# Second attention: the products of the values' and the output's weights are made in the preparation

## The diff under test

The eight products move from the first four units into the preparation, on three PSUM tiles of their own. ScalarE copies each one out twice, to `nw[0]` (fp32r) and to `made_nw` (fp32, in SBUF). VectorE makes the lower parts from `made_nw`, four in each of the first two units, with no wait before each. The product of the values' bias stays in unit 3, and TensorE's wait for all lower parts moves from unit 4 to unit 5. The tiles `pT` are allocated earlier, so that they take the room of the preparation's tiles.

```diff
+            made_nw = sb("a1_made_nw", [P, KD, NH, D], F32, r)
+            psN = [ps(f"a1_psN{i}", [P, KD, D], F32, r) for i in range(3)]
 # the preparation, TensorE
                     pe.wait_ge(o_in, 16)
+                    for h in range(NH):
+                        if h % 2 == 0:
+                            pe.wait_ge(s["v_done"], h // 2 + 1)
+                        at_least(pe, s["n_out"], h - 2)
+                        for a in range(KD):
+                            ins = pe.matmul(psN[h % 3][:, a, :], vT[:, h, a * P:(a + 1) * P], rawo[:, h, :], start=True, stop=True)
+                        ins.then_inc(s["n_done"], 1)
 # the preparation, ScalarE
+                    for h in range(NH):
+                        act.wait_ge(s["n_done"], h + 1)
+                        act.activation(nw[0][:, :, h, :], psN[h % 3][:], ACT.Copy)
+                        act.activation(made_nw[:, :, h, :], psN[h % 3][:], ACT.Copy).then_inc(s["n_out"], 1)
 # the units
-        PER_UNIT = 2
+        PER_UNIT = 4
 # TensorE
-                def product(h):
-                    at_least(pe, s["n_lo"], h - 2)
-                    for a in range(KD):
-                        ins = pe.matmul(psN[h % 3][:, a, :], vT[:, h, a * P:(a + 1) * P], rawo[:, h, :], start=True, stop=True)
-                    ins.then_inc(s["n_done"], 1)
-                    pe.wait_ge(s["n_lo"], NH - 2)
-                    if n * PER_UNIT < NH:
-                        product(n * PER_UNIT)
-                    if n * PER_UNIT < NH:
-                        product(n * PER_UNIT + 1)
-                    if n == NH // PER_UNIT - 1:
+                    if n == LAG_U - 1:
                         values_bias()
-                    if n == NH // PER_UNIT:
+                    if n == LAG_Y:
                         pe.wait_ge(s["n_lo"], NH)
 # ScalarE
-                def product(h):
-                    act.wait_ge(s["n_done"], h + 1)
-                    act.activation(nw[0][:, :, h, :], psN[h % 3], ACT.Copy).then_inc(s["n_hi"], 1)
 # VectorE
-                def product(h):
-                    dve.wait_ge(s["n_hi"], h + 1)
-                    dve.tensor_tensor(nw[1][:, :, h, :], psN[h % 3], nw[0][:, :, h, :].bitcast(F32), ALU.subtract)\
+                def lower_product(h):
+                    dve.tensor_tensor(nw[1][:, :, h, :], made_nw[:, :, h, :], nw[0][:, :, h, :].bitcast(F32), ALU.subtract)\
                        .then_inc(s["n_lo"], 1)
                     if n < NU:
                         queries(n)
                     if n * PER_UNIT < NH:
-                        product(n * PER_UNIT + 1)
-                    if n == NH // PER_UNIT - 1:
+                        for h in range(n * PER_UNIT, (n + 1) * PER_UNIT):
+                            lower_product(h)
+                    if n == LAG_U - 1:
                         sum_bias()
```

More of the change, by code:

```diff
@@ L1276, in attention_1 @@
             bvw = sb("a1_bvw", [P, NH, P], F32, r)
+            made_nw = sb("a1_made_nw", [P, KD, NH, D], F32, r)
+            psN = [ps(f"a1_psN{i}", [P, KD, D], F32, r) for i in range(3)]
             psW = [ps(f"a1_psW{i}", [P, 2, D], F32, r) for i in range(2)]
-            names = "q_hi k_hi steps combined stats_done v_turned v_done centred normed".split()
+            names = "q_hi k_hi steps combined stats_done v_turned v_done n_done n_out centred normed".split()
             s = {n: sem(f"a1w_{n}", r) for n in names}
@@ L1344, in attention_1 @@
             kvT[i] = [sb(f"a1_kvT{n}{i}", [P, KD, 2, 2, P], F32R, c) for n in ("hi", "lo")]
+            if i == 1:
+                pT = [[sb(f"a1_pT{n}{i}", [P, 2, 2, 2, P], F32R, c) for n in ("hi", "lo")] for i in range(2)]
         zeros = sb("a1_zeros", [P, D // 2], F32, c)
@@ L1348, in attention_1 @@
         probs = [sb(f"a1_probs{i}", [P, 2, 2 * P], F32, c) for i in range(2)]
-        pT = [[sb(f"a1_pT{n}{i}", [P, 2, 2, 2, P], F32R, c) for n in ("hi", "lo")] for i in range(2)]
         u = [[sb(f"a1_u{n}{i}", [P, KD, 2 * P], F32R, c) for n in ("hi", "lo")] for i in range(2)]
@@ L1361, in attention_1 @@
                  "exp_done rsum_done p_done t_done pt_hi pt_lo u_done u_hi u_lo y_done x_done const_done zeroed w1_in w2_in w_hi "
-                 "m1_in m1_const stats_done chain combined entered links bv_wide n_done n_hi n_lo b_done b_sum").split()
+                 "m1_in m1_const stats_done chain combined entered links bv_wide n_lo b_done b_sum").split()
         s = {n: sem(f"a1_{n}", c) for n in names}
-        psN = [t[:] for t in psU] + [psY[:]]
         psB = psY[:, 0, :]
-        PER_UNIT = 2
+        PER_UNIT = 4
         rawo = begun["weights"]["o"]
```

## The computation

```python
xn = _layernorm(x, gamma_media, beta_media)
ln = _layernorm(latents, gamma_lat, beta_lat)
q = ln @ Wq + bq
kv = jnp.concatenate([xn, ln], axis=1) @ Wkv + bkv
k, v = jnp.split(kv, 2, axis=-1)
q, k, v = (to_heads(q), to_heads(k), to_heads(v))
attn = jax.nn.softmax(jnp.einsum('bhid,bhjd->bhij', q * DH ** (-0.5), k), axis=-1)
out = jnp.einsum('bhij,bhjd->bhid', attn, v)
return out.transpose(0, 2, 1, 3).reshape(b, -1, INNER) @ Wo + bo
```

## Where the time went without the edit

| | |
|---|---|
| median of 3 runs | 1100.98 us (1098.83 to 1102.03) |
| the profiled execution's own time | 1100.82 us |
| its span in the profile | 1099.1 us |
| mean granted TensorE clock | 0.944 |
| TensorE busy | 963.2 us (88%) |
| VectorE busy | 771.1 us (70%) |
| ScalarE busy | 609.0 us (55%) |
| GpSimd busy | 238.3 us (22%) |

### One profiled run, no edit

How to read it: one execution, slowest core, us unless ns; L and a number is a source line. 1 busy time by engine, 2 the same in 40 slices (tenths; PEclk the granted TensorE clock), 3 DMA queues, 4 the chain that set the end, 5 groups by cost and what they waited for, 6 DMA issues and landing times. The chain is left out here.

```text
span 1099.1 us, 23002 instructions
## 1 busy us (share of the span) xinstructions
PE 963.2 (88%) x8426; PEld 900.8 (82%) x8426; DVE 771.1 (70%) x1924; ACT 609.0 (55%) x1452; POOL 238.3 (22%) x307
## 2 busy tenths in 40 slices
PE   4799999877798388999999999999979899899992
PEld 3687887667687367989999999999979799899992
DVE  5777777568486657878676777776676777566655
ACT  2576666347597354555555555555547345476660
POOL 3434342204200341010101010000000000556732
PEclk9899999878898778999999999999998999999996
DMA  8421111001355220000000000003006000435417
GB/s 259 127 86 60 40 59 41 1 1 49 115 174 121 68 64 1 20 1 21 1 21 5 17 20 1 20 1 97 1 1 193 1 1 1 109 118 163 143 55 259
DMA packets 66030, 69.70 MB, mean 63 GB/s; under 512 B 14336, under 2 KB 56832, under 8 KB 65792
## 3 DMA queue, kind: packets, MB, share of 16 engines
q1 hardware_dynamic: 59424, 53.28, 16.0%
q0 software_dynamic: 5376, 14.69, 4.5%
q10 hardware_dynamic: 1120, 0.27, 0.2%
HBM read 46.20 MB, written 22.02 MB: 62 GB/s over the span
## 5 line engine op out<-in xcount | busy, mean ns | idle before, releaser
L1426 PE MATMUL a_psK<-a_kvThi,a_wk 128*128 128x512 f32 x256 | 98.1, 424 | 1.9 <-DVE a_kvTlo L1644 1.4
L307 POOL TENSOR_SCALAR t_neg<-t_raw,t_nthr 128x256 bf16<-128x256 f32 (+1 forms) x54 | 60.8, 1141 | 110.3 <-DVE t_nthr L498 110.3
L1485 PE MATMUL a_psY<-a_nwhi,a_uhi 128*128 128x256 f32 x256 | 73.8, 288 | 5.1 <-DVE a_ulo L1677 5.1
L1556 ACT ACTIVATE a_probs<-a_psS,a_softmax 128x256 f32<-128x256 f32 x128 | 59.6, 471 | 31.8 <-DVE a_softmax L1659 31.8
L1466 PE MATMUL a_psU<-a_pThi,a_tokhi 128*128 128x256 f32 x256 | 72.4, 283 | 0.0
L1466 PE MATMUL a_psU<-a_pTlo,a_tokhi 128*128 128x256 f32 x256 | 72.4, 283 | 0.0
L1466 PE MATMUL a_psU<-a_pThi,a_toklo 128*128 128x256 f32 x256 | 72.4, 283 | 0.0
L1485 PE MATMUL a_psY<-a_nwlo,a_uhi 128*128 128x256 f32 x256 | 72.3, 282 | 0.0
L1485 PE MATMUL a_psY<-a_nwhi,a_ulo 128*128 128x256 f32 x256 | 72.2, 282 | 0.0
L1546 ACT ACTIVATE a_khi<-a_psK,a_bk 128x512 fp32r<-128x512 f32 x64 | 44.1, 689 | 50.3 <-PE a_psK L1426 50.3
L1617 POOL TENSOR_TENSOR a_toklo<-a_kv,a_tokhi 128x512 fp32r<-128x512 f32 x16 | 22.1, 1382 | 229.4 <-ACT a_tokhi L1541 229.4
(11 more groups left out here) (388 smaller groups left out, 3210.9 us busy)
## 6 DMA issues: line engine op xcount, KB each, us to landing
t_raw<-in_L_ffn_expert_w SPq DMA_DIRECT2D x16, 512.0 KB, 3.9
f_raw<-in_fc_T SPq DMA_DIRECT2D x16, 512.0 KB, 4.4
m_results<-a_zeros SPq DMA_DIRECT2D x8, 512.0 KB, 3.5
m_sorted<-m_zeros SPq DMA_DIRECT2D x1, 3072.0 KB, 12.7
e_xin<-m_sorted SPq DMA_DIRECT2D x24, 128.0 KB, 2.4
m_expert_out<-e_y SPq DMA_DIRECT2D x24, 128.0 KB, 1.7
a_rawkv<-in_L_xattn_Wkv SPq DMA_DIRECT2D x2, 1024.0 KB, 5.9
m_n<-in_sh_T SPq DMA_DIRECT2D x2, 1024.0 KB, 7.7
```

What stands on the lines that cost most here:

```text
L307: ins = pool.tensor_scalar(neg[:, own], raw[h % NRAW][:, own], nthr[h % 2][:, n:n + 1], None, ALU.is_lt)
L1426: ins = pe.matmul(psK[:].rearrange("p b t -> p (b t)"), wk[x][:, a, h * DH:(h + 1) * DH], kvT[pair % 2][y][:, a, :, :, :].rearrange("p b m ...
L1485: ins = pe.matmul(psY[:, b, :], u[ch % 2][x][:, f, hh * P:(hh + 1) * P], nw[y][:, f, 2 * j + hh, :], start=first, stop=last, skip_group_ch ...
L1556: act.activation(probs[n % 2][:, b, :], psS[n % 2][:, b, :], ACT.Exp, bias=nmax[:, n % NM, b:b + 1], accum_out=sums[:, n % NM, b:b + 1]).t ...
```

## Expected

The prediction took TensorE and VectorE to bound the first units together, and VectorE alone after the change. Its terms, -4.5 - 1.2 + 0.4 = -5.3 us, took 1100.98 to about 1095.7 us, range 1091.5 to 1100.5 us.

## On the chip

The edit saved 0.71% of the run time.

| | before | after |
|---|---|---|
| median, 11 runs each | 1101.1 us (1098.83 to 1104.4) | 1093.52 us (1091.86 to 1096.5) |
| ratio | | 0.9929, 95% interval 0.9914 to 0.9945 |
| span of the profiled execution | 1099.1 us | 1091.8 us |
| mean granted TensorE clock | 0.944 | 0.952 |
| TensorE busy | 963.2 us | 960.8 us |

The kernel became 7.6 us faster; the interval runs from 6.1 to 9.5 us. I had forecast 5.3 us.

The account below looks back on a forecast made before the run.

Parts of the forecast that it names:

- only VectorE's gaps would come back: First units: of the products' time taken off TensorE, only VectorE's gaps return, 4 to 5 us, entered as -4.5 us.
- the 8.9 us of products: First units: TensorE time of the eight products taken off there, priced as 1.68 + 7 x 1.03 us.
- VectorE alone: First units after the change: VectorE is the only bound, since its eight subtractions of about 0.6 us each stay.
- TensorE might keep its clock through a shorter stop: Restart at 420.86, four transposes in 1.09 us: a shorter stop may keep the clock, another 1 to 1.5 us.
- the preparation would end 0.4 us later: Preparation: last copy ends at about 386.9, 0.4 us after VectorE's end, so the barrier moves by 0.4 us.
- The way to the other side: Slow products end the preparation 3.7 us later, bunched subtractions hold up unit 1's keys; nothing won in units, 1104.5 us.

## Afterwards

### Why the prediction was right about the direction and too small in size

The main cause: in the kernel before, VectorE's list set the pace of the first units. The change took 5.1 us of waits for copies out of that list, so that TensorE could restart after its longest stop, in unit 3, 4.6 us earlier, and TensorE's stop before the restart shrank from 4.29 to 1.65 us, after which the clock stayed at 2.4 GHz and the next matmuls took 3.3 instead of 5.9 us. The stretch in which the second attention's pipeline fills, from the first key matmul (`psK`) to the first `psU` matmul, fell from 34.9 to 27.7 us.

Other kernels size the parts. Keeping TensorE busy through its stop in the kernel before, with nothing else changed, brought the stretch to 31.9 us, 3.0 us less: 2.6 us of it are the clock behind the stop, and 0.3 us lie ahead of the edit, where the first product ran slowly for a shorter time. The changed kernel with the matmuls of the products also done at their old places took 30.4 us (30.3 us in a second trace): a further 1.5 us, which is 2.8 us won in unit 3, where VectorE no longer waits for copies, less 1.3 us lost before it. Without those matmuls it took 27.7 us (27.4 us again): the last 2.7 to 3.0 us, from TensorE's freed time. The order of this split is mine; the parts overlap, and in another order they would be sized otherwise.

Where the gain lies does not depend on that order. The first three units (0 to 2) take 16.0 us before and 15.8 us after. VectorE's 2.7 us of waits for copies are gone there, but it now makes all eight lower parts in them instead of four, at about 0.6 us each, and the four more use up what is won. Unit 3, up to TensorE's restart, falls from 13.0 to 8.6 us. In the kernel before VectorE made the other four lower parts in it and waited 2.4 us for copies, together 4.8 us; in the kernel after it has neither and waits 0.4 us for another copy. That is an estimate of 4.4 us, and 4.4 us were measured. The rest, 2.6 us, is the clock behind the restart. The other parts of the change were not tested by themselves; by the profile TensorE waits for no lower part of the products within this stretch, before or after.

- **That only VectorE's gaps would come back of the 8.9 us of products, 4 to 5 us (taken as 4.5).** The size was right, and so, in the main, was the reason. TensorE's restart after the stop came at 420.86 us before and 416.93 us after, in an execution that began the units 0.6 us later: 4.6 us earlier. That VectorE led before the change is shown: leaving its lower parts out of the kernel before, with TensorE's load kept, shortened the stretch by 6.1 us and the kernel to 1093.87 us. After the change its trace shows VectorE waiting 0.7 us in the stretch once the first keys are there. But TensorE stands close behind, which "VectorE alone" leaves out: putting the matmuls back cost 2.7 to 3.0 us, and taking all 5.0 us of VectorE's subtractions out of the changed kernel won 2.8 us. The 8.9 us, which did not enter the sum, was too much: it adds up recorded lengths, and these overlap the next matmul. The product recorded as 1.03 us from 396.82 is followed by the next matmul at 397.50, 0.68 us later; by such spacings the eight take about 6.4 us.
- **That TensorE might keep its clock through a shorter stop, for 1 to 1.5 us (taken as 1.2).** This is the mis-sized step. The mechanism was right; it measured 2.6 us. The prediction named the four transposes at the restart and did not say how far the slow stretch reaches. The whole stretch to the first `psU` matmul, 23 records of TensorE, runs at about 1.2 GHz (granted clock 0.51), 5.9 us in all, against 3.3 us at 2.4 GHz. Filling the stop of the kernel before gave the same 3.3 us. By the Trainium skill, "TensorE: Matmul & The Clock Gate", Part 1, TensorE's default is the throttled state and activity releases it. The traces agree: 0.51 of the clock behind a stop of 4.29 us and 1.00 behind one of 1.65 us.
- **That the preparation would end 0.4 us later.** It ended no later: 18.5 us in both kernels. ScalarE's pair of copies was priced at 1.15 us by the recorded length of one (0.60 us), but the copies start 0.48 us apart, 0.96 us a pair, and TensorE ran at 2.4 GHz from 377 us on, 2 us after the first product, so that ScalarE was through 2.5 us before VectorE.
- **The way to the other side: slow products in the preparation and bunched subtractions that hold up the keys.** The first did not happen. The second did: TensorE waited 2.61 us in unit 2 where it had not waited before, and the first three units won 0.2 us in all. With the subtractions left out of the changed kernel unit 3 began 2.8 us earlier. What was won in unit 3 and behind it was not touched, so the time did not turn. The sums of this way were off as well: 3.7 us on top of 1100.98 is 1104.7 and not 1104.5, and eight products of 1.68 us from 374.7 with a last pair of copies end at 389.3, which is 2.8 us behind VectorE's end and not 3.7.

The terms as measured are 4.6 + 2.6 + 0.0 = 7.2 us at the first `psU` matmul, and 0.4 us was given back in the rest of the second attention, so 6.8 us; the time fell by 7.6 us with an interval of 6.1 to 9.5 us. The 0.8 us between them is not explained; it is less than other blocks differ between executions. The measured 1093.52 us is 2.2 us below the forecast and inside its range of 1091.5 to 1100.5 us.

What stays open: with the matmuls put back the kernel took 1102.3 us in one comparison and 1099.1 us in another, where the stretch accounts for 2.7 to 3.0 us above the changed kernel's 1093.7 us. Both of its traces show a start of the second mixture that took 34.0 instead of 29.6 to 29.7 us at a granted clock of 0.75 instead of 0.89. Whether that kernel always meets it there, or both traces did so by chance, was not settled; over all eight traces this start took 29.1 to 34.0 us. Spreading the eight subtractions over more units, against the 2.61 us wait, was not tried; leaving them out won 2.8 us.

### What to carry to other kernels

Where two engines are near balance in a stage, ask what a relief of one leaves of the other: the gain is the idle time that disappears and not the work that was moved. Look also at where moved work is put: bunched ahead of steps that the other engine waits for, it gives the gain of those units back. Price a stop of TensorE at the stop plus the slow matmuls behind it, read to the point where the granted clock is back at full, and not by the first group after it. This holds where TensorE leads behind the stop; where it soon waits for another engine again, the slow matmuls can be free. Work moved into another engine's long idle time is free as long as it is priced by the spacing of starts and ends before the engine that closes the block.

### What the runs showed of the hardware that was not expected

A stop of 4.29 us of TensorE cost a further 2.6 us by the clock, while stops of 1.5 to 1.65 us in the same place cost nothing more (six traces: 0.63 us for the four transposes behind them, against 1.09 us). The length of the stop does not settle it alone. In the changed kernel the granted clock was 0.54 in the 3.7 us that begin 0.6 us behind the stop of 2.61 us. In its second trace the first transposes after the preparation ran at full clock behind a stop of 3.73 us, and the next ones slowly behind one of 1.42 us:

```profile
384.31 0.63 PE L1430 MATMUL a_psT<-ident,a_kv 128*128 128x128 f32 x4 [3.73 <-PEq L1284]
...
386.36 1.12 PE L1430 MATMUL a_psT<-ident,a_kv 128*128 128x128 f32 x4 [1.42 <-DVE a_kvTlo L1638]
```

The clock also moved time far away from any edit. The first matmuls of the second mixture, the same 192 instructions, took 25.2 us of TensorE's time in the kernel after and 30.0 us in both traces with the load put back; that one stretch is worth 4.3 us, more than half of the whole change. The Trainium skill, "TensorE: Matmul & The Clock Gate", Part 1, says that the number of slow matmuls at a start differs between runs of one kernel. The traces of the changed kernel agree: the first four transposes after its preparation took 1.09 us in one and 0.63 us in the other. The start of the second mixture was the same in both traces of each of the two kernels that were traced twice, so there a cause that lies in the kernel is not excluded. A difference of a few us in the whole time is therefore to be looked up in the trace of the stage before it is put down to an edit.
